# Expert weights moved in 128 KB pieces, one at a time, under the ODE stage of a conv and attention hybrid

## The chip, the cores and the metric

One Trainium2 chip, one core. The metric is the device time of one execution in microseconds; lower is better. The kernel drives TensorE (PE), VectorE (DVE), ScalarE (ACT), GpSimd (POOL) and the DMA engines; transfers are issued from the queues of SyncE (SP) and POOL.

## What is computed

Input x is 4 x 128 x 16 x 32 in float32. Four layers follow one another: two attention blocks over the 512 tokens of each image; an attention over the batch and then a neural ODE; a dilated window attention; a mixture of 8 experts (top 2) whose linear layers are KAN layers, that is a SiLU base and eight B-splines per input. Two parts matter here.

The ODE takes the first token of each image and makes 511 Runge-Kutta steps, one after the other, of a network with two hidden layers of 512:

```
h = tanh(y @ W1.T + b1); h = tanh(h @ W2.T + b2); f(y) = h @ W3.T + b3
k1 = f(y); k2 = f(y + dt/2*k1); k3 = f(y + dt/2*k2); k4 = f(y + dt*k3)
y <- y + dt*(k1 + 2*k2 + 2*k3 + k4)/6
```

The experts need their spline weights multiplied by scalers, for each of 8 experts and three layers:

```
spline = einsum('nic,oic->no', b_splines(x), spline_w * scaler[..., None])
```

## The kernel before

The program consists of five stages in a row, each with its own blocks for the five queues: `global_attention`, `batch_attention`, `flow` (the ODE), `window_attention` and `experts`. The product of spline weights and scalers doesn't depend on x. So it is made ahead: expert 7 in the first stage, experts 0 to 6 under the ODE, and the scaled weights are kept in DRAM (`w12_scaled`, `w3_scaled`), from which `experts` reads them (L1351, L1355).

In `flow`, weights W2 and W13 (the product of the third and the first layer) are split into float16 parts, and a step consists of four evaluations of two products each. `product` (its matmuls are recorded on L842) writes 48 matmuls of 128 x 128 by 128 x 4; ScalarE applies tanh to the sums in PSUM (L925 and L932, twice, for a float16 and a float32 copy), VectorE makes the low parts with a scan (L993) and seeds PSUM again (L1002, L1005, L1008, L1018), and GpSimd collects (L798 to L811). Every engine waits for another within the step. The 511 steps are 7 rounds (`Fori`) of UN = 73 unrolled steps; at the end of a round all engines meet, and semaphores are cleared.

The preparation of an expert's weights runs under a round. The class `ExpertWeights` has one set of tiles in SBUF: `first` [128, 2, 9, 256] and `second` [128, 2, 9, 128] in float32, and the scalers. SP's queue loads the set with nine transfers (L1050 to L1055: for each of the first two layers 1024 KB of spline, 128 KB of base and 128 KB of scaler weights, then the same for the third layer), waits for `ew_scaled`, stores it with two (2304 KB on L1081, 1152 KB on L1082), waits for both stores and goes on with the next expert. VectorE scales the set in 52 half parts (L1072, L1075, L1077), one in each of the steps 4 to 55 of a round, in the second evaluation, between the seed of p1 and the scans of the second layer. Ahead of the first of them, in step 4, it waits for all nine loads. The loads of the first round are issued at the start of the stage, behind the stage's own weights (L771); those of the later rounds after the stores, in the round before.

Of the kernel before, what the change touches and what calls it, by code (L numbers as in the profile page):

```python
# [23 lines left out]
C = 128  # L24
# [9 lines left out]
FF = 256  # L34
NB = 8
NF = NB + 1
# [15 lines left out]
class Signals:  # L52
# [3 lines left out]
    def __init__(self, nc, stage):  # L56
        self.nc, self.stage, self.sem, self.per, self.n = nc, stage, {}, {}, {}
# [636 lines left out]
def flow(nc, t):  # L694
# [14 lines left out]
    with ExitStack() as ctx:  # L709
        def sb(name, shape, dt=F32):  # L710
            return ctx.enter_context(nc.sbuf_tensor(name, shape, dt))

        sg = Signals(nc, "flow")
# [9 lines left out]
        def wait(eng, name, n, w):  # L723

            sg.wait(eng, name, w * step[name] + n)

        def turn(eng):

            eng.wait_ge(sg.sem["ready"], 2)
            eng.drain()  # L730
# [8 lines left out]
        third, minus, twice, base = sb("third", [P, NV]), sb("minus", [P, NV]), sb("twice", [P, NV]), sb("base", [P, NV])  # L739
# [13 lines left out]
        raw = ExpertWeights(sb, "f")  # L753
# [14 lines left out]
        @block.sync  # L768
        def _(sp):
            for dst, src in loads:  # L770
                sg.up(sp.dma_start(dst, src), "fl_loads", 16)  # L771
            for e in range(STEPS // UN):
                raw.load(sp, t.dram, e, sg, "ew_load")
                sg.wait(sp, "ew_scaled", e + 1)
                raw.store(sp, t, e, sg, "ew_store")
                sg.wait(sp, "ew_store", 16 * ExpertWeights.STORES * (e + 1))

        @block.gpsimd
        def _(pool):
# [164 lines left out]
        def _(dve):  # L944
# [46 lines left out]
            def low(H, h, L, layer, e, n, w):  # L991
                wait(dve, f"h{layer}", 2 * (G * e + n + 1), w)
                sg.up(dve.tensor_tensor_scan(flat(cols(L, GROUPS[n])), flat(cols(H, GROUPS[n])), flat(cols(h, GROUPS[n])), -1.0, ALU.mult, ALU.add), f"lo{layer}")  # L993

            with dve.Fori(0, STEPS // UN) as i:
                turn(dve)
                for w in range(UN):
                    for e in range(4):
                        for n in range(G):
                            low(H1, h1, L1, 1, e, n, w)  # L1000
                        before = r[:, (e + 3) % 4, :]
                        sg.up(dve.tensor_copy(mb(before), sums(p1)), "copied")  # L1002
                        wait(dve, "copied", e + 1, w)
                        if e < 3:
                            seed = dve.scalar_tensor_tensor(out=sums(p1), in0=mb(r[:, 3, :]), scalar=(1.0 / 3.0, 1.0 / 3.0, 1.0 / 6.0)[e], in1=mb(hb[:]), op0=ALU.mult, op1=ALU.add)  # L1005
                        else:
                            wait(dve, "base", 6, w)
                            seed = dve.scalar_tensor_tensor(out=sums(p1), in0=mb(r[:, 2, :]), scalar=2.0, in1=mb(base[:]), op0=ALU.mult, op1=ALU.add)  # L1008
                        sg.up(seed, "seed1")
                        if e == 1 and 4 <= w < 4 + 2 * ExpertWeights.PARTS:  # L1010
                            if w == 4:
                                dve.wait_ge(sg.sem["ew_load"], i * (16 * ExpertWeights.LOADS) + 16 * ExpertWeights.LOADS)
                            ins = raw.scale_half(dve, (w - 4) // 2, w % 2)
                            if w == 3 + 2 * ExpertWeights.PARTS:
                                sg.up(ins, "ew_scaled")
                        for n in range(G):
                            low(H2, h2[:, e], L2, 2, e, n, w)
                        sg.up(dve.tensor_copy(sums(p2), mb(b2s[:])), "seed2")  # L1018
# [17 lines left out]
class ExpertWeights:  # L1036


    LOADS, STORES, PARTS = 9, 2, 3 * NB + 2

    def __init__(self, sb, n):
        self.first, self.second = sb(f"raw12_{n}", [P, 2, NF, FF]), sb(f"raw3_{n}", [P, 2, NF, C])
# [2 lines left out]
    def load(self, eng, dram, e, sg, loaded):  # L1045
        first, second = self.first, self.second
        whole = lambda n: dram[n][e]
        halves = lambda n: whole(n).rearrange("p (k x) -> p k x", k=2)
        for w in range(2):
            sg.up(eng.dma_start(first[:, w, 0:NB, :].rearrange("p c o -> p (c o)"), whole(f"spline{w + 1}")), loaded, 16)  # L1050
            sg.up(eng.dma_start(first[:, w, NB, :], whole(f"base{w + 1}")), loaded, 16)
            sg.up(eng.dma_start(self.s12[:, w, :], whole(f"scaler{w + 1}")), loaded, 16)
        sg.up(eng.dma_start(second[:, :, 0:NB, :].rearrange("p k c o -> p k (c o)"), halves("spline3")), loaded, 16)
        sg.up(eng.dma_start(second[:, :, NB, :], halves("base3")), loaded, 16)
        sg.up(eng.dma_start(self.s3[:], halves("scaler3")), loaded, 16)  # L1055

    def scale(self, dve, n):
        first, second = self.first, self.second
        if n < 2 * NB:
            x = first[:, n % 2, n // 2, :]  # L1060
            return dve.tensor_tensor(x, x, self.s12[:, n % 2, :], ALU.mult)
        if n < 3 * NB:
            x = second[:, :, n - 2 * NB, :]
            return dve.tensor_tensor(x, x, self.s3[:], ALU.mult)
        x = (first if n == 3 * NB else second)[:, :, NB, :]
        return dve.tensor_scalar(x, x, 0.5, None, ALU.mult)
# [751 lines left out]
```

## Time and profile before

| | us |
|---|---|
| median of 3 runs | 7892.87 |
| lowest and highest run | 7875.75 and 7894.28 |
| the profiled execution's own time | 7864.81 |
| its span, first to last instruction | 7863.0 |
| busy in the span: PE, DVE, ACT, POOL | 7113.7, 3692.3, 3045.9, 1245.4 |

All times in the rows are counted from the span's start. The `flow` stage lasts from about 838 to 6657 us. A row of waits gives who waited for whom, the us in total, the number of times and the longest; "issue" as releaser means that the profile shows nothing that the engine waited for. A row of the timeline gives start, duration, engine, line, operation and tiles, and in brackets the idle time before it with what ended it. SPq is the DMA queue of SyncE.

### The profile page before, as it was taken

To read this page: it belongs to the slowest core of one execution; us is meant where nothing else is said; L and a number is where in the kernel's file an instruction comes from. 1 tells how busy PE (TensorE), PEld (TensorE's weight loads), DVE (VectorE), ACT (ScalarE), POOL (GpSimd) and SP (SyncE) were. 2 spreads that over 40 slices of the span, in tenths; PEclk is the share of its full clock that TensorE was granted. 3 is DMA by queue.
4 is the path that set the end of the run, shared out by engine and by line. 5 is a ranking of instruction groups with operands and counts; after the bars stand their busy time and mean duration, and the time that the engine had idled before them with its cause. 6 is when DMAs were issued, how large, how long until landed. Compare 5 with 4: busy or idle time off the path is not lost. (4 is left out here: it accounts for less than half of the span.)

```text
span 7863.0 us, 452418 instructions
## 1 busy us (share of the span) xinstructions
PE 7113.7 (90%) x201621; PEld 6454.8 (82%) x201621; DVE 3692.3 (47%) x16941; ACT 3045.9 (39%) x18260; POOL 1245.4 (16%) x5237
## 2 busy tenths in 40 slices
PE   8896699999999999999999999999999998547886
PEld 3231599999999999999999999999999997436775
DVE  5344444444444444344444444444444443539997
ACT  2232233333333333333333333333333332328886
POOL 1000122112212222122212221222112221010001
PEclk7685555555555555555555555555555555668887
DMA  1000000100010000100010001000100000012332
GB/s 48 0 1 20 32 5 5 43 5 5 5 43 5 5 5 11 37 5 5 5 43 5 5 5 43 5 5 5 43 5 5 5 23 6 0 48 112 117 118 82
DMA packets 45133, 189.84 MB, mean 24 GB/s; under 512 B 7155, under 2 KB 27318, under 8 KB 33030
## 3 DMA queue, kind: packets, MB, share of 16 engines
q1 hardware_dynamic: 38662, 145.18, 4.8%
q8 instruction: 1583, 25.94, 1.4%
q0 software_dynamic: 4480, 15.38, 0.6%
q14 instruction: 408, 3.34, 0.1%
HBM read 122.93 MB, written 37.62 MB: 20 GB/s over the span
## 5 line engine op out<-in xcount | busy, mean ns | idle before, releaser
L842 PE MATMUL p<-H,W 128*128 128x4 f16 x130816 | 5324.2, 167 | 70.9 <-ACT h L925 30.3
L842 PEld LDWEIGHTS p<-H,W 128*128 128x128 f16 x130816 | 4918.9, 105 | 92.5 <-issue 35.5
L993 DVE TENSOR_TENSOR_SCAN L<-H,h 128x24 f16<-128x24 f16 x8176 | 1694.6, 208 | 3245.7 <-ACT h L925 1910.8
L842 PE MATMUL p<-L,W2D 128*128 128x4 f16 x32704 | 2122.0, 168 | 60.4 <-issue 55.3
L842 PE MATMUL p<-L,W13D 128*128 128x4 f16 x32704 | 2111.5, 168 | 15.8 <-issue 13.4
L842 PEld LDWEIGHTS p<-L,W2D 128*128 128x128 f16 x32704 | 1743.5, 104 | 81.1 <-issue 62.4
L842 PEld LDWEIGHTS p<-L,W13D 128*128 128x128 f16 x32704 | 1742.4, 104 | 28.3 <-issue 19.5
L925 ACT ACTIVATE H<-p 128x8 f16<-128x8 f32 x4088 | 758.0, 186 | 1854.6 <-PE p L842 1854.5
L932 ACT ACTIVATE H<-p 128x8 f16<-128x8 f32 x4088 | 759.4, 186 | 1810.9 <-PE p L842 1736.6
L925 ACT ACTIVATE h<-p 128x8 f32<-128x8 f32 x4088 | 724.3, 177 | 4.4
L932 ACT ACTIVATE h<-p 128x8 f32<-128x8 f32 x4088 | 719.3, 176 | 0.0
L802 POOL TENSOR_TENSOR twice<-r 128x16 f32<-128x16 f32 x511 | 110.2, 216 | 2479.6 <-DVE r L1002 2479.6
L1439 PE MATMUL e_ph<-e_FX,e_W 128*128 128x256 f32 x1656 | 385.5, 396 | 89.8 <-DVE e_FX L1635 89.8
L1439 PEld LDWEIGHTS e_ph<-e_FX,e_W 128*128 128x128 f32 x1656 | 330.5, 200 | 143.3 <-issue 94.2
L809 POOL TENSOR_TENSOR outer<-h 128x16 f32<-128x16 f32 x511 | 118.1, 231 | 1389.7 <-ACT h L932 1389.7
L1018 DVE COPY p<-b2s 128x16 f32<-128x16 f32 x2044 | 330.1, 162 | 0.0
L509 DVE TENSOR_REDUCE nmq<-pA 128x1 f32<-128x512 f32 x256 | 169.7, 686 | 292.1 <-PE pA L272 271.9
L1005 DVE SCALAR_TENSOR_TENSOR p<-r,hb 128x16 f32<-128x16 f32 x1533 | 280.7, 183 | 52.6
L1002 DVE COPY r<-p 128x16 f32<-128x16 f32 x2044 | 303.4, 148 | 0.0
L408 ACT ACTIVATE PT<-pC 128x512 f32<-128x512 f32 x256 | 143.2, 598 | 403.5 <-PE pC L282 403.4
L1454 PE MATMUL e_po<-e_F,e_W 128*128 128x256 f32 x828 | 205.7, 402 | 41.3 <-DVE e_F L1635 41.3
L1454 PEld LDWEIGHTS e_po<-e_F,e_W 128*128 128x128 f32 x828 | 159.8, 199 | 76.7 <-DVE e_F L1635 56.1
(378 smaller groups left out, 4817.2 us busy)
## 6 DMA issues: line engine op xcount, KB each, us to landing
e_W<-w_scaled SPq DMA_DIRECT2D x23, 2304.0 KB
e_W<-w_scaled SPq DMA_DIRECT2D x23, 1152.0 KB, 5.3
raw_f<-in_spline SPq DMA_DIRECT2D x21, 1024.0 KB, 6.8
w_scaled<-raw_f SPq DMA_DIRECT2D x7, 2304.0 KB, 8.9
w_scaled<-raw_f SPq DMA_DIRECT2D x7, 1152.0 KB, 11.1
raw<-in_spline POOLq DMA_DIRECT2D x3, 1024.0 KB, 7.0
rows_in<-zeros POOLq DMA_DIRECT2D x4, 768.0 KB, 11.8
e_xs<-rows_in SPq DMA_DIRECT2D x12, 256.0 KB, 5.7
```

Of the source, the lines that this page charges most:

```text
L408: sg.up(act.activation(PT[u % 8][:], pC[(UNITS * n + u) % 3][:], ACT.Exp), "prob")
L509: sg.up(dve.tensor_reduce(nmq[n % 2][:, j, at:at + 1], pA[(UNITS * n + u) % 3][:], AX.X, ALU.max, negate=True), "a_max")
L809: sg.seq(pool, pool.tensor_tensor(outer[:], h2[:, 0, :, 0], h2[:, 3, :, 0], ALU.add), "hsum")
L842: ins = pe.matmul(out[:, m, 0:B], weights, x, start=False, stop=(left[m] == 0 and n == len(terms) - 1), skip_group_check=True)
L925: sg.up(act.activation(mb(cols(x[:, :, 0], q)), sums(p1[:, q[0]:q[-1] + 1]), ACT.Tanh, scale=factor[c]), "h1")
L932: sg.up(act.activation(mb(cols(x, q)), sums(p2[:, q[0]:q[-1] + 1]), ACT.Tanh, scale=scale), "h2")
L993: sg.up(dve.tensor_tensor_scan(flat(cols(L, GROUPS[n])), flat(cols(H, GROUPS[n])), flat(cols(h, GROUPS[n])), -1.0, ALU.mult, ALU.add), f"l ...
L1002: sg.up(dve.tensor_copy(mb(before), sums(p1)), "copied")
L1005: seed = dve.scalar_tensor_tensor(out=sums(p1), in0=mb(r[:, 3, :]), scalar=(1.0 / 3.0, 1.0 / 3.0, 1.0 / 6.0)[e], in1=mb(hb[:]), op0=ALU.mu ...
L1018: sg.up(dve.tensor_copy(sums(p2), mb(b2s[:])), "seed2")
L1439: ins = pe.matmul(ph[w][n % 2][:, TILE * o:TILE * o + TILE], W12[n % 2][:, w, f, P * o:P * o + P], FX[m % 2][:, f, TILE * (n % 2):TILE * ( ...
L1454: ins = pe.matmul(po[:, 0:TILE], W3[n % 2][:, o, f, :], F2[:, f, o, :], start=(at == 0 and o == 0), stop=(f == NB - 1 and o == 1))
```

## The change

Under the ODE, SP's queue calls `load_slowly` and `store_slowly` in place of `load` and `store`. `load_slowly` cuts an expert's raw weights into 30 pieces of 128 KB (each basis of a spline by itself, the bases and the scalers as before), `store_slowly` cuts the scaled ones into 27 of 128 KB, and ahead of each piece SP waits until the one before it has landed. The order of loads, scaling and stores, their bytes and places in SBUF and DRAM, and the first stage's expert 7 stay as they were; VectorE's wait in step 4 counts 30 loads in place of nine.

```diff
             for e in range(STEPS // UN):
-                raw.load(sp, t.dram, e, sg, "ew_load")
+                raw.load_slowly(sp, t.dram, e, sg, "ew_load")
                 sg.wait(sp, "ew_scaled", e + 1)
-                raw.store(sp, t, e, sg, "ew_store")
-                sg.wait(sp, "ew_store", 16 * ExpertWeights.STORES * (e + 1))
+                raw.store_slowly(sp, t, e, sg, "ew_store")
...
                             if w == 4:
-                                dve.wait_ge(sg.sem["ew_load"], i * (16 * ExpertWeights.LOADS) + 16 * ExpertWeights.LOADS)
+                                dve.wait_ge(sg.sem["ew_load"], i * (16 * ExpertWeights.SLOW_LOADS) + 16 * ExpertWeights.SLOW_LOADS)
...
+    SLOW_LOADS = 3 * (NB + 2)
...
+    def load_slowly(self, eng, dram, e, sg, loaded):
+        def piece(dst, src):
+            sg.wait(eng, loaded, sg.n[loaded])
+            sg.up(eng.dma_start(dst, src), loaded, 16)
+
+        whole = lambda n: dram[n][e]
+        halves = lambda n: whole(n).rearrange("p (k x) -> p k x", k=2)
+        for w in range(2):
+            for c in range(NB):
+                piece(self.first[:, w, c, :], whole(f"spline{w + 1}")[:, FF * c:FF * c + FF])
+            piece(self.first[:, w, NB, :], whole(f"base{w + 1}"))
+            piece(self.s12[:, w, :], whole(f"scaler{w + 1}"))
+        for c in range(NB):
+            piece(self.second[:, :, c, :], halves("spline3")[:, :, C * c:C * c + C])
+        piece(self.second[:, :, NB, :], halves("base3"))
+        piece(self.s3[:], halves("scaler3"))
+
+    def store_slowly(self, eng, t, e, sg, stored):
+        def piece(dst, src):
+            sg.wait(eng, stored, sg.n[stored])
+            sg.up(eng.dma_start(dst, src), stored, 16)
+
+        first, second = self.first[:].rearrange("p w c o -> p (w c o)"), self.second[:].rearrange("p k c o -> p (k c o)")
+        for n in range(2 * NF):
+            piece(t.w12_scaled[e][:, FF * n:FF * n + FF], first[:, FF * n:FF * n + FF])
+        for n in range(NF):
+            piece(t.w3_scaled[e][:, FF * n:FF * n + FF], second[:, FF * n:FF * n + FF])
+        sg.wait(eng, stored, sg.n[stored])
```

## Rows read from the trace of the kernel before

**Rows 1.** The page: span, TensorE, GB/s in 40 slices, the queue of code.

```profile
span 7863.0 us, 452418 instructions
PE 7113.7 (90%) x201621; PEld 6454.8 (82%) x201621; DVE 3692.3 (47%) x16941; ACT 3045.9 (39%) x18260; POOL 1245.4 (16%) x5237
...
GB/s 48 0 1 20 32 5 5 43 5 5 5 43 5 5 5 11 37 5 5 5 43 5 5 5 43 5 5 5 43 5 5 5 23 6 0 48 112 117 118 82
...
q8 instruction: 1583, 25.94, 1.4%
```

**Rows 2.** Waits of TensorE from 880 to 6640 us: total us, times, longest.

```profile
PE p L842 <- issue: 98.4, 179, 3.8
```

**Rows 3.** Timeline of TensorE, 1497.5 to 1525 us, its instructions after a wait.

```profile
1506.91 0.27 PE L842 MATMUL p<-L,W2D 128*128 128x4 f16 x4 [3.54 <-issue]
...
1516.90 0.51 PE L842 MATMUL p<-H,W 128*128 128x4 f16 x13 [2.53 <-issue]
...
1522.85 0.27 PE L842 MATMUL p<-L,W2D 128*128 128x4 f16 x4 [2.19 <-issue]
```

**Rows 4.** Windows: length, PE, PEld, DVE, ACT, POOL busy, clock, DMA share, GB/s.

```profile
1497.00:1523.00 26.00, 17.74 (x618) 17.42 (x615) 7.74 (x47) 6.33 (x51) 3.16 (x14) 0.50 0.74 290
...
sum 177.00, PE 123.85 PEld 121.67 DVE 53.31 ACT 44.65 POOL 21.97; mean PE 17.69 PEld 17.38 DVE 7.62 ACT 6.38 POOL 3.14
...
1550.00:1690.00 140.00, 138.53 (x4879) 137.48 (x4877) 58.93 (x357) 50.94 (x408) 28.11 (x125) 0.50 0.02 5
```

**Rows 5.** Waits of TensorE, 1498 to 1510 us, and 6425 to 6446 us.

```profile
PE p L842 <- issue: 3.5, 1, 3.5
...
PE p L842 <- issue: 4.2, 2, 3.8
```

**Rows 6.** DMA queues (packets, MB, share): 1498 to 1523 us; calm 1570 to 1595 us.

```profile
q1 hardware_dynamic: 1840, 7.47, 76.2%
q8 instruction: 4, 0.07, 1.0%
...
q8 instruction: 7, 0.11, 1.9%
```

**Rows 7.** Timeline of SP's queue: issue time, duration, line, tiles.

```profile
843.94 0.43 SPq L1050 DMA_DIRECT2D raw_f<-in_spline  x1
...
1498.16 0.36 SPq L1081 DMA_DIRECT2D w_scaled<-raw_f  x1
1498.56 0.43 SPq L1082 DMA_DIRECT2D w_scaled<-raw_f  x1
1509.65 0.34 SPq L1050 DMA_DIRECT2D raw_f<-in_spline  x1
```

**Rows 8.** DMA issues: KB each, median us to landing; last row tile e_xs, 256 KB.

```profile
w_scaled<-raw_f SPq DMA_DIRECT2D x7, 1152.0 KB, 11.1
...
rows_out<-e_ys SPq DMA_DIRECT2D x23, 128.0 KB, 1.8
raw_f<-in_base SPq DMA_DIRECT2D x21, 128.0 KB, 6.5
...
out_x<-stream SPq DMA_DIRECT2D x4, 256.0 KB, 2.2
...
DMA to landing us min/median/max: 2.9/5.7/6.8
```

**Rows 9.** Timeline: TensorE's first matmul of the stage; VectorE's seeds before scaling.

```profile
848.38 0.58 PE L851 MATMUL p<-stream,ones 128*128 128x4 f32 x2 [12.46 <-DMA b<-in_L_ffn_b]
...
931.60 0.18 DVE L1005 SCALAR_TENSOR_TENSOR p<-r,hb 128x16 f32<-128x16 f32 x1
...
1754.70 0.18 DVE L1005 SCALAR_TENSOR_TENSOR p<-r,hb 128x16 f32<-128x16 f32 x1
```

**Rows 10.** Waits of SP's queue: the end of its block in this stage.

```profile
SPq L709 <- PEq L709: 216.7, 1, 216.7
```

**Rows 11.** Windows, a loaded one, columns as in rows 4.

```profile
1512.00:1514.00 2.00, 2.00 (x78) 2.00 (x76) 0.95 (x6) 0.56 (x5) 0.00 (x0) 0.50 0.96 394
```

**Rows 12.** DMA queue, 1500 to 1501 us, in the store.

```profile
q1 hardware_dynamic: 16, 0.29, 72.0%
```

## Prediction

> **What bounds the kernel now.** I read the page first. TensorE is busy for 90% of the span, and the stretch that matters, some 5750 of 7863 us, is the ODE stage, where the 40 slices of the span show 5 GB/s moved, except for single ones that jump to 32 or 43 [rows 1]. Each of the 511 steps is a chain of small products, tanh and scans in which every engine waits for another, so any delay of TensorE is a delay of the end. The page's chain that ended last covers only the expert stage and says nothing of this one.
>
> Second, the list of who waited for whom on TensorE between 880 and 6640 us: TensorE waited 98.4 us for nothing that the profile names ("issue"), in 179 pieces of up to 3.8 us [rows 2]. Third, where these sit. Around 1500 us, exactly where one expert's scaled weights are written back and the next one's raw weights fetched, TensorE stands still three times, for 3.54, 2.53 and 2.19 us, with "issue" as releaser [rows 3]. There are seven such places: six with a store and the following load, and a last one with a store alone. The table of windows gives their price without any releaser: in 177 us of the seven, TensorE is busy 123.85 us; in a calm stretch it is busy 138.53 of 140 us, 98.95%, at the same granted clock of 0.50 (1.2 GHz) [rows 4]. At that share the seven would hold 175.1 us of work, so **51.3 us** are lost in them. The list of waits over the same places adds up to 51.5 us in 13 short windows, of which the first and the last are shown [rows 5]. Two independent readings agree.
>
> Why TensorE stands still: the DMA table of 25 us around such a place counts 4 packets of kind "instruction", a calm 25 us counts 7 [rows 6]. The page has 1583 of them on q8 with 25.94 MB, 16.4 KB each [rows 1], and a calm stretch thus takes one every 3.6 us: the loop is unrolled over 73 steps, so its code is read all the time. While 7.47 MB of weights pass, code comes late, and TensorE runs dry. It ran on for 5 us after the first store was issued (from 1498.16 us to 3.54 us before 1506.91 [rows 3, 7]), so it isn't the memory port that is short but the supply of code that arrives behind a deep queue of data.
>
> **What the change does, part by part.** The bytes stay the same: 30 loads and 27 stores of 128 KB against nine loads and two stores. The order of the SP queue stays: store of expert e, its completion, load of the next. Each of the 57 now waits for the one before. No engine but SP issues anything new, and nothing is queued behind SP in this stage but its own block's end.
>
> *Time of a piece.* Before shows single transfers on SP's queue with nothing waiting behind them: 128 KB stored takes 1.8 us from issue to landing, 256 KB stored 2.2 us, 256 KB loaded 2.9 us at the least [rows 8]. After the last landing SP issues again at once: the second store issued at 1498.56, with 11.1 us to landing, is followed by an issue at 1509.65 [rows 7, 8]. So I take 1.8 us for a stored piece and, halving the size below the 2.9 us load by the 0.4 us that the two store rows differ by, 2.5 us for a loaded piece; 1.8 and 2.9 us are the ends. The base rows, 128 KB as well, take 6.5 us [rows 8], but those stand behind a megabyte of spline weights, which a piece no longer does. The Trainium skill ("DMA: Bandwidth & Descriptors", sections "Anatomy of one DMA" and "Rules for kernel authors") speaks against small transfers: it wants 1 MiB or more in each, and its fit of 2.0 us plus size over 436 GB/s makes 2.3 us of a piece, an estimate; at that price the 57 pieces would be 131 us of transfer per expert and the sum below would stay as it is.
>
> *First group.* The stage's own weights are issued first and hold TensorE until 848.38 us; the first raw load is issued at 843.94 us [rows 7, 9]. The first piece lands at about 848.5, the other 29 follow: 848.5 + 29 x 2.5 = 921 us. VectorE comes to its wait for them after the seed at 931.60 us, in step 4 of the first round [rows 9]. That is 10 us of cover; the break-even piece is (931.6 - 848.5)/29 = 2.87 us. With 2.9 us VectorE would be late by 1 us: cost 0 to 1 us, taken as 0. Behind that wait on VectorE stand the second layer's low-part scans, for which TensorE waits, so a late load would be paid in full.
>
> *The six later groups.* Store and load of a group: 27 x 1.8 + 30 x 2.5 = 124 us from 1498 us, so done at about 1622; VectorE asks for them at 1754.7 us [rows 9]. Cover 132 us; break-even 256.6/57 = 4.5 us a piece. The last group has 27 stores, 49 us, against 216.7 us that SP waits at the end of its block after both long ones have landed [rows 10]. Cost nothing; if the cover were gone the price is in the second rival.
>
> *What goes away.* The 51.3 us of the seven places. In 124 us of a group, the data are now in the engines for only 57 x 0.33 us (128 KB at the 394 GB/s of a loaded window [rows 11]) = 19 us, in crumbs of 0.33 us instead of 10 us on end. Code that is asked for then waits for a crumb at most. The row for what lateness TensorE bears: in the store, code kept TensorE running for some 5 us while packets queued, far above 0.33 us. Below: none of the stall comes back, 51 us gained. Above: every one of the 124/3.6 = 34 code packets of a group is late by a whole crumb and TensorE has no reserve: 34 x 0.33 x 7 = 79 us lost. By the time a crumb is in flight (19 of 124 us, 15%) it would be 79 x 0.15 = 12 us; with the reserve, near nothing. I take 1 us. What is late next after the stalls: nothing that the profile shows; the step goes back to its chain of products, tanh and scans.
>
> Sum against the profiled execution: 7864.81 - 51.3 + 1 = 7814.5 us. That execution lies 28 us under the median of the three runs, 7892.87, which is itself near their top (7875.75 to 7894.28). Timed runs are what is asked for, so I subtract the same 50 us from the median: **7843 us**.
>
> **The rivals.**
> *The lateness is spread, not removed.* The stalls follow the bytes, not the depth of the queue: each piece holds up code a little, and 57 x 7 small delays add up to what thirteen long ones did. For it: the bytes are the same, and even the calm stretch has tiny issue waits (98.4 - 51.5 = 47 us over the stage [rows 2, 5]), so the reserve is sometimes used up. Against: 5 us of work in front of the first stall. For the gain to vanish, 51/79 = 65% of all code packets would have to meet a whole piece with no reserve. Time: 7893 us, within the 0.3% (24 us) that a measurement of this kernel can tell from no change. The Trainium skill ("DMA: Bandwidth & Descriptors", "Queues, rings and completion order") says that an engine alternates between queues packet by packet; by that, code would always wait for one packet of data, in either kernel, and this rival would gain ground. The fall from 7 to 4 code packets in 25 us, with 8 us lost, fits a wait much longer than one packet of the store, 16 of which keep the 16 engines 72% busy in 1 us, 0.72 us each [rows 12].
>
> *Slower: a piece takes over 4.5 us.* Place: VectorE's wait for the load in step 4 of every round. At 5 us a piece the first group is 848.5 + 145 - 931.6 = 62 us late, the six others 57 x 5 - 256.6 = 28 us each; 62 + 170 - 51 = 181 us, 8074 us. It decides from 4.5 us a piece, where the first group alone costs 47 us and eats the gain. For it: 6.5 us for 128 KB in the loads of before. Against: that row is queueing; 1.8 to 2.9 us alone.
>
> *The pieces hold up code each time* (the 79 us bound, 28 us net): 7921 us, slower.
>
> That the transfers aren't slowed at all can't be: each piece waits for the count of the one before.
>
> **How the numbers follow.** Chances: stalls gone 0.79, spread 0.14, long pieces 0.05, each packet held up 0.02. So faster by over 0.3% 0.79, within it 0.14, slower 0.07. The forecast's own range: from the profile's 7814.5 less 15 us for a lower run of before, 7800, to the median less half of the gain, 7868. To leave no more than 2 in 10 out, I reach a part of the way into the spread case: 7800 to 7882 us.
>
> **What would show it.** Right: TensorE's issue waits between 880 and 6640 us fall from 98.4 to some 47 us with none above 3 us outside the turns of the loop; GB/s in the slices after a store becomes flatter; 57 issues per group at 1.8 to 2.5 us distance; VectorE's first scaling still near 932 us; no wait on the load. Wrong: VectorE waits for the load at step 4 (long pieces), or issue waits stay near 98 us in many more and shorter ones (spread). If the stall isn't late code at all but the memory's load, steps under the pieces would be longer throughout, each by a little.

## The result and the profile after

The changed kernel takes 7870.08 us (median of 22 runs, 7836.38 to 7886.63) against 7898.61 us (22 runs): the ratio is 0.9966, 95% interval [0.9951, 0.9981], some 27 us less, between 15 and 39. The ratio is a little beyond the 0.3% that were taken as the bound, though its interval reaches back over it, and the gain is about half of the 50 us forecast.

The spans of the two profiled executions say the opposite at first sight: 7863.0 us before, 7873.2 us after. The queue of SP shows why they can't be used: the batch attention's first weights, issued before any changed line runs, go out at 693.75 us before and at 716.86 us after. These 23 us belong to the first stage, where the granted clock from 300 to 500 us was 0.68 in one execution and 0.58 in the other; over all traces of this study that issue lies between 682 and 722 us, with or without the change. So the two are compared within the ODE.

TensorE's waits from 880 to 6640 us in the changed kernel (releaser, total us, times, longest):

```profile
PE p L841 <- issue: 75.3, 237, 1.3
PE p L841 <- ACT h L924: 31.6, 7, 6.7
```

Against [rows 2], the total fell by 23 us, not by 51, and the longest from 3.8 to 1.3 us, but there are 58 waits more. The 19 waits of over 2 us at the seven places are gone, and something small has come.

The page's 40 slices of GB/s and its DMA issues (KB each, median us to landing):

```profile
GB/s 48 0 0 20 31 5 5 23 25 5 5 11 36 5 5 5 43 5 5 5 43 5 5 5 38 10 5 5 31 16 5 5 22 6 0 45 114 117 117 82
...
w_scaled<-raw_f SPq DMA_DIRECT2D x189, 128.0 KB, 1.7
raw_f<-in_spline SPq DMA_DIRECT2D x168, 128.0 KB, 2.6
```

A slice is 197 us, wider than the 135 us that a group now takes, so the slices hide most of the flattening. The pieces land in 1.7 us (stored) and 2.6 us (loaded); 1.8 and 2.5 had been taken.

SP's queue at the first group of the rounds, merged by tile (start, time from the first to the last issue):

```profile
1522.54 50.10 SPq L1080 DMA_DIRECT2D w_scaled<-raw_f  x27
1574.04 19.42 SPq L1062 DMA_DIRECT2D raw_f<-in_spline  x8
...
1656.74 0.34 SPq L1062 DMA_DIRECT2D raw_s_f<-in_scaler  x1
```

27 stores in 50 us, 30 loads in 85 us, some 114 us before VectorE asks for the set (it makes its seed in step 4 of that round at 1773.76 us). In the first round the last load is issued at 942.67 us, and VectorE makes its seed, which precedes the wait, at 955.98 us, in step; no wait on a load appears anywhere. Where the time is now shows in the windows (columns as in [rows 4]): stores from 1526 to 1552 us, loads up to 1617 (the window from 1565 us still holds 8 us of stores), calm from 1660.

```profile
1526.00:1552.00 26.00, 25.68 (x900) 25.35 (x898) 10.59 (x65) 9.25 (x74) 5.23 (x24) 0.50 0.22 71
1565.00:1591.00 26.00, 24.84 (x865) 24.48 (x863) 10.41 (x63) 8.87 (x72) 4.51 (x20) 0.50 0.21 60
1591.00:1617.00 26.00, 24.80 (x854) 24.22 (x852) 10.20 (x62) 8.72 (x72) 4.75 (x22) 0.50 0.20 52
...
1660.00:1690.00 30.00, 29.81 (x1057) 29.65 (x1055) 12.63 (x78) 11.00 (x88) 6.78 (x30) 0.50 0.02 5
```

Under the stores TensorE is busy 98.8% of the time, as in calm; under the loads 95.5%. TensorE's instructions after a wait, in the loads:

```profile
1599.91 0.27 PE L841 MATMUL p<-L,W13D 128*128 128x4 f16 x4 [0.24 <-issue]
1607.68 0.27 PE L841 MATMUL p<-L,W2D 128*128 128x4 f16 x4 [0.27 <-issue]
1611.97 0.27 PE L841 MATMUL p<-L,W13D 128*128 128x4 f16 x4 [0.52 <-issue]
1619.74 0.27 PE L841 MATMUL p<-L,W2D 128*128 128x4 f16 x4 [0.28 <-issue]
```

They come 3.9 to 4.3 us apart or at twice that: the spacing of the code packets [rows 6]. In the loads of this group 8 of 23 code packets are followed by a wait of a quarter to half a microsecond, where before three in a group were followed by one of 2 to 4 us.

That TensorE waits for code, which the prediction had only inferred, can be read from the landing times of the 16.4 KB code packets (q8) in the two traces. Every one of the 179 issue waits before and of the 237 after ends 1.1 to 1.7 us after such a packet has landed; of moments taken at random, 16 in 100 lie so behind a landing. The landings are 3.7 us apart on average. At the 19 long waits they are 5.8 to 7.6 us apart, and the wait is what exceeds 3.6 to 4.1 us. The late packets don't take longer (0.9 to 1.0 us each in front of the three waits of [rows 3], 1.1 us as a rule); they start late.

**A measure for this.** GpSimd's last add of a step (`hist_h`) marks the steps. Before, around the first group:

```profile
1482.81 0.22 POOL L811 TENSOR_TENSOR hist_h<-both,inner 128x16 f32 x1 [0.19 <-POOL both L810]
1494.06 0.22 POOL L811 TENSOR_TENSOR hist_h<-both,inner 128x16 f32 x1 [0.19 <-POOL both L810]
1508.73 0.22 POOL L811 TENSOR_TENSOR hist_h<-both,inner 128x16 f32 x1 [0.19 <-POOL both L810]
1524.67 0.22 POOL L811 TENSOR_TENSOR hist_h<-both,inner 128x16 f32 x1 [0.19 <-POOL both L810]
1536.19 0.22 POOL L811 TENSOR_TENSOR hist_h<-both,inner 128x16 f32 x1 [0.19 <-POOL both L810]
```

One step takes 14.7 us, the next 15.9, a common one 11.1. I call "the places" the time of the intervals 53 to 71 between these marks, counted from 0 in each of the seven rounds, in which the transfers run, less 19 calm intervals each; a calm step is the mean of the intervals 7 to 52 of the same trace. (Interval 53 is step 54 where a round's steps are counted from 0.) Before: 56.0 us, near the 51.3 and 51.5 us of the prediction's two readings. After: 23.9 us. Starting both stretches one step earlier changes these sums by about 3 us at most.

### The profile page after: what moved, and what is told of

Same layout as the page of the kernel before. It is cut to its first block and busy times, and to the rows that moved or that the text cites. A ratio compares the mean times of both kernels' runs of the same rounds, so it can differ in the third digit from the quotient of the medians.

```text
span 7873.2 us, 452752 instructions
## 1 busy us (share of the span) xinstructions
PE 7147.8 (91%) x201621; PEld 6460.0 (82%) x201621; DVE 3685.5 (47%) x16941; ACT 3037.6 (39%) x18260; POOL 1241.9 (16%) x5237
```

## The experiments

Places and ratios of all the kernels; in a row with several numbers each is another trace or timing, on a chip of its own.

| kernel | places, us | ratio to before, 95% interval |
|---|---|---|
| before | 56.0; 57.1; 60.4 | 0.9995 [0.9978, 1.0012] against itself |
| the change | 23.9; 20.8; 20.1; 21.0 | 0.9966 [0.9951, 0.9981]; untimed; 0.9986 [0.9966, 1.0006]; 0.9949 [0.9930, 0.9968] |
| stores in pieces only | 41.2; 17.4; 29.7 | 0.9924 [0.9901, 0.9947]; 0.9955 [0.9935, 0.9975]; 0.9952 [0.9934, 0.9971] |
| loads in pieces only | 61.1 | 0.9977 [0.9963, 0.9990] |
| pieces without waits | 39.1 | 0.9968 [0.9955, 0.9981] |
| no transfers | 9.9 | 0.9933 [0.9915, 0.9951] |
| large transfers, small packets | 52.4 | untimed |
| nine loads in turn | 22.6 | 0.9972 [0.9955, 0.9989] |
| loads of 64 KB | 15.6; 21.3 | 0.9972 [0.9954, 0.9989]; 0.9928 [0.9909, 0.9947] |

**One half of the change at a time.** Stores only:

```diff
-                raw.load_slowly(sp, t.dram, e, sg, "ew_load")
+                raw.load(sp, t.dram, e, sg, "ew_load")
...
-                                dve.wait_ge(sg.sem["ew_load"], i * (16 * ExpertWeights.SLOW_LOADS) + 16 * ExpertWeights.SLOW_LOADS)
+                                dve.wait_ge(sg.sem["ew_load"], i * (16 * ExpertWeights.LOADS) + 16 * ExpertWeights.LOADS)
```

> Only the stores in 27 pieces one at a time, loads in nine large transfers again. Theory (late code; the stored pieces cost nothing, the loaded ones hold code up a little): of some 51 us of issue waits in the seven places the store's part, about 25 us (3.3 to 3.8 us each), is gone, the load's part of 2.2 to 5.2 us each stays, and the steps right after the loads are no longer 0.45 us longer. ODE steps from the first to the last collected sum: some 5711 us against 5735.6 before. Rival (the whole gain of the change is chance in other stages): no stall longer or shorter than before, 5736 us.

Loads only:

```diff
-                raw.store_slowly(sp, t, e, sg, "ew_store")
+                raw.store(sp, t, e, sg, "ew_store")
+                sg.wait(sp, "ew_store", 16 * ExpertWeights.STORES * (e + 1))
```

> Only the loads in 30 pieces one at a time, stores in two large transfers. Theory: the one long wait of 3.3 to 3.8 us per store stays; the load's waits of 2 to 2.5 us are replaced by nine or so waits of 0.2 to 0.6 us at the code packets, some 4 us per round, so that cutting the loads gains next to nothing: ODE steps about 5731 us. Rival (pieces cost nothing in either direction and the missing gain is elsewhere): 5709 us.

TensorE's waits around the first group, first with stores in pieces only (the loads are issued from 1580.90 us), then with loads in pieces only:

```profile
1581.13 0.27 PE L841 MATMUL p<-L,W2D 128*128 128x4 f16 x4 [0.27 <-issue]
1587.07 0.27 PE L841 MATMUL p<-L,W13D 128*128 128x4 f16 x4 [2.17 <-issue]
1593.28 0.51 PE L841 MATMUL p<-H,W 128*128 128x4 f16 x13 [2.52 <-issue]
```

```profile
1504.17 0.27 PE L842 MATMUL p<-L,W2D 128*128 128x4 f16 x4 [4.09 <-issue]
```

Each half removes its own long waits and leaves the other's. With the stores cut the last round, which has a store alone, costs 1.5 us instead of 6.3 (6.1 and 3.6 in the other traces of before); with only the loads cut the places stay as before, 61.1 us. So the stores carry the gain and cutting the loads trades two long waits for many short ones. The timings of both halves gave more than their places do: 0.9924 is 60 us where the places fell by 15, and 0.9977, with an interval below 1, is 18 us where they didn't fall; the granted clocks at the end of this section account for part of both. The absolute times of the ODE (5756.5 and 5782.4 us) miss their forecasts by 45 and 51 us, of which 25 and 29 come from calm steps, 11.08 us on the chip of the first trace and 11.13 and 11.14 here; from here on only differences within a trace or a chip count.

**Pieces, but no wait between them.**

```diff
-            sg.wait(eng, loaded, sg.n[loaded])
...
-            sg.wait(eng, stored, sg.n[stored])
```

> All 57 pieces of 128 KB, but without the wait between them (27 stores in a row, 30 loads in a row). Theory (depth of the queue ahead of code): the long waits are back, 3 us and more, since SP issues a piece every 0.45 us and the queue fills; ODE steps about 5730 us. Rival (size of the packets: an engine alternates between queues, so 1 KB packets let code pass however many are queued): no wait above 1.3 us, ODE steps as after, 5723 us or less.

Measured: no wait above 1.4 us, places 39.1 us, ratio 0.9968. The expected return of the long waits didn't come. But the run doesn't decide between depth and packet size, for no depth came about: SP issued the 27 stores over 22 us, one per 0.8 us, and a piece still landed in 2.2 us. Loads were issued faster, 30 in 20 us, and landed in 2.9 us.

**Depth with small packets.** The transfers stay large and are issued without waits between them (10 loads and 4 stores in place of 9 and 2), but the tiles' rows are padded, so that nothing longer than 1 KB is contiguous in SBUF:

```diff
-        self.first, self.second = sb(f"raw12_{n}", [P, 2, NF, FF]), sb(f"raw3_{n}", [P, 2, NF, C])
+        self.first, self.second = sb(f"raw12_{n}", [P, 2, NF, FF + 16])[:, :, :, 0:FF], sb(f"raw3_{n}", [P, 2, NF, C + 16])[:, :, :, 0:C]
...
```

> The kernel before with its large transfers (10 loads, 4 stores, all issued at once), but rows of the tiles in SBUF padded by 16 elements, so that they move in packets of 1 KB and 512 bytes instead of 18, 9, 8 and 4 KB. Depth theory (code stands behind all data queued ahead): the long waits of 2 to 4 us stay, 50 us in all. Packet theory (code gets its turn between packets): no wait above 1.5 us, and the places cost under half of the 51 us.

The DMA queues from 1520 to 1545 us in it (packets, MB, share), and TensorE's waits there:

```profile
q1 hardware_dynamic: 8383, 6.70, 82.7%
q8 instruction: 4, 0.07, 1.0%
```

```profile
1528.90 0.27 PE L842 MATMUL p<-L,W2D 128*128 128x4 f16 x4 [2.72 <-issue]
1534.03 0.27 PE L842 MATMUL p<-L,W13D 128*128 128x4 f16 x4 [1.36 <-issue]
1544.56 0.27 PE L842 MATMUL p<-L,W2D 128*128 128x4 f16 x4 [3.24 <-issue]
```

8383 data packets instead of 1840 [rows 6], the same 4 code packets, long waits of 2.7 and 3.2 us, and places of 52.4 us. What counts is how much data is under way ahead of code, not the size of the packets that the trace counts. Deep queues and busy DMA engines came together, 76.2% in the kernel before [rows 6] and 82.7% here, so these two aren't told apart.

**No transfers at all.** Only the first set is loaded, and its scaling runs on in each round. The kernel leaves out the scaled weights of experts 0 to 6: their unscaled ones are copied in DRAM in the first stage and used instead.

```diff
-            for e in range(STEPS // UN):
-                raw.load_slowly(sp, t.dram, e, sg, "ew_load")
-                sg.wait(sp, "ew_scaled", e + 1)
-                raw.store_slowly(sp, t, e, sg, "ew_store")
+            raw.load_slowly(sp, t.dram, 0, sg, "ew_load")
+            sg.wait(sp, "ew_scaled", STEPS // UN)
...
```

> No weights are moved in the ODE but the first set of raw weights; VectorE scales that one set seven times, and the experts compute with unscaled weights of experts 0 to 6, which are copied in DRAM in the first stage (that makes the first stage other than before, so only the ODE's steps are compared). Theory: all long waits gone, the steps 53 to 66 as long as the others, 11.05 to 11.1 us; issue waits 880 to 6640 us near 47 us; ODE steps about 5684 us. Rival (the missing 20 us of gain don't come from the pieces): the same as after, some 5720 us.

The places cost 9.9 us, the floor and also the noise of the measure: before lies 46 to 51 us above it, the change 10 to 14. The issue waits are 63.3 us, not the 47 expected, and the ODE takes 5721.6 us, 38 more than forecast, 21 of them from calm steps of 11.12 us.

**Both kernels on one chip, unchanged, untimed.**

> The kernel before once more, so that steps are compared on one chip. Both theories (pieces hold code up; the calm steps just differ): three waits of 2.2 to 3.8 us per group again and 50 to 56 us in all above the calm steps; by the first theory the calm steps (7 to 53 of a round) are as long as in the next run, within 0.03 us, by the second they are 0.04 us shorter than those of the change.

> The changed kernel once more. Theory (loaded pieces hold code up): steps 57 to 66 are 0.35 to 0.5 us longer than the calm ones, 3 to 4 us a round, the stores cost under 1 us a round, and the ODE is 25 to 30 us shorter than in the run of the kernel before on the same chip. Rival (calm steps are longer with the change): the ODE is some 13 us shorter.

The ODE, from the first to the last step, fell from 5785.0 to 5729.9 us, 55 us, of which 36 are in the places (57.1 to 20.8) and 18 in calm steps of 11.164 against 11.128 us. In the first pair of traces it was the other way round, 11.082 before and 11.126 after, and the ODE fell by 12.8 us for 32 us less in the places. So calm steps differ by execution and chip, to either side. Both runs agree with the first theory on the places, but not on the ODE, which fell by 55 us where 25 to 30 were expected: single spans are no measure of a change this small.

**Which transfer holds code up.** The change with 100 extra pieces from step 8 on, of another kind in each round, one at a time:

```diff
+            def more(e):
+                spline = t.dram["spline1"][e]
+                for n in range(100):
+                    c = slice(FF * (n % NB), FF * (n % NB) + FF)
+                    dst, src = {1: (xtra[:, 0, :], spline[:, c]), 2: (xtra[:, 0, :], xtra[:, 1, :]),
+                                3: (t.xdram[:, 0, :], spline[:, c]), 4: (t.xdram[:, 0, :], xtra[:, 1, :]),
+                                5: (xwide[0:16, :], spline[16 * (n % NB):16 * (n % NB) + 16, :]),
+                                6: (xtra[:, 0, 0:16], spline[:, 16 * n:16 * n + 16])}.get(e, (None, None))
...
```

> The changed kernel with 100 extra pieces, one at a time, from step 8 on, of another kind in each round: none; DRAM to SBUF 128 KB (128 rows of 1 KB); SBUF to SBUF 128 KB; DRAM to DRAM 128 KB; SBUF to DRAM 128 KB; DRAM to SBUF 128 KB as 16 rows of 8 KB; DRAM to SBUF 8 KB (128 rows of 64 bytes). If it is reading DRAM beside the code that costs, the 1st and 3rd kinds lengthen their some 20 steps by 0.4 us and the 2nd and 4th don't; if it is writing into SBUF, the 1st and 2nd; if it is any piece at the moment of a code packet, all of 128 KB alike. Stored pieces cost near nothing in all theories so far.

The windows of that kernel, one per round, in this order of kinds: none; DRAM to SBUF; SBUF to SBUF; DRAM to DRAM; SBUF to DRAM; DRAM to SBUF in rows of 8 KB; DRAM to SBUF of 8 KB (columns as before):

```profile
1020.00:1250.00 230.00, 227.21 (x7990) 225.18 (x7987) 100.06 (x602) 83.04 (x666) 46.46 (x206) 0.50 0.02 5
1840.00:2060.00 220.00, 207.42 (x7163) 203.59 (x7160) 89.94 (x542) 74.45 (x596) 41.51 (x184) 0.50 0.21 55
2680.00:2900.00 220.00, 209.53 (x7225) 205.57 (x7223) 90.43 (x544) 74.98 (x601) 41.94 (x186) 0.50 0.17 54
3520.00:3740.00 220.00, 204.57 (x7097) 201.41 (x7094) 89.08 (x537) 73.72 (x591) 41.99 (x186) 0.50 0.17 49
4350.00:4500.00 150.00, 146.13 (x5065) 143.78 (x5061) 63.21 (x381) 52.88 (x424) 30.03 (x133) 0.50 0.22 74
5180.00:5400.00 220.00, 206.79 (x7141) 202.95 (x7139) 89.21 (x539) 74.16 (x594) 42.13 (x187) 0.50 0.17 49
6010.00:6150.00 140.00, 137.53 (x4814) 136.08 (x4811) 60.54 (x364) 49.98 (x402) 28.03 (x124) 0.50 0.07 9
```

TensorE is busy for 98.8% with none, 97.4% with stored pieces and 98.2% with the 8 KB ones, but for 93.0 to 95.2% with the four others. Their steps take 11.72 to 11.89 us, against 11.0 to 11.2 in the same rounds once the extra pieces have passed: 0.5 to 0.9 us a step, and 0.17 us a loaded piece (0.79 us over 21 steps, in which some 95 pieces pass). All three hypotheses fall: copies within DRAM cost as much as loads, so it isn't writing into SBUF; copies within SBUF do too, so it isn't reading DRAM; and the stored pieces, of the same size and at a higher rate, don't. Each kind ran in one round of one trace. What spares code under a store stays open.

**Sizes of loaded pieces.** Nine loads one at a time, and 60 of 64 KB, those of the first round all at once (in each, stores as in the change):

```diff
+            piece(first[:, w, 0:NB, :].rearrange("p c o -> p (c o)"), whole(f"spline{w + 1}"))
...
```

> Stores in pieces as in the change; the nine loads keep their sizes of 1024 and 128 KB but go one at a time. Depth theory: a megabyte holds code up for about 2.6 us, so single waits of up to 1.5 us or so are seen, and the places cost between the change's 22 and the 38 us of nine loads at once. If what matters is only that transfers don't overlap, they cost 22 us or less.

```diff
+                for h in range(2):
+                    piece(self.first[:, w, c, C * h:C * h + C], whole(f"spline{w + 1}")[:, FF * c + C * h:FF * c + C * h + C])
...
```

> Stores as in the change; loads in 60 pieces of 64 KB one at a time (the first round's 60 without waits, so that VectorE isn't late in step 4). If the residual cost of loaded pieces goes with their bytes, the places cost 22 us again, spread over about 11 steps; if it goes with their number, some 40 us; if a smaller piece lets code pass within TensorE's reserve, under 12 us, and this beats the change by 10 us.

with, on the same chip, stores in pieces only and the change, as above:

> Stores in pieces, loads large, timed again in five rounds, beside the change itself on the same chip, since the first timing (ratio 0.9924) gave more than its own trace explains. Theory (by the steps 53 to 65 of the rounds, the sum above calm steps: before 57, the change 22, this kernel 38 us): ratio near 0.9976, slower than the change by some 16 us. Rival (cutting the loads costs more than it saves, and this kernel is the better one): ratio near 0.993, faster than the change by 20 us or more.

> The change itself, timed again. Theory: steps 53 to 65 some 22 us above calm ones in all, ratio 0.9955 (35 us less than before). Rival of the prediction (nothing comes back, 50 us): ratio 0.9937.

Nine loads in turn cost 22.6 us with single waits of up to 2.7 us, the change 20.1 us, the 64 KB pieces 15.6 us, stores alone 17.4 us. All lie within 7 us, and no two of the four intervals are apart: here this kernel's timing can't rank them. The 0.9986 of the change is above what its places give: 37.7 us less than the mean of before, 0.9952 of the 7843.49 us on this chip, which lies outside the interval; hence the last four runs.

**Four kernels on one chip, with a control: before, the change, stores only, loads of 64 KB.**

> The kernel before against itself, with a profile on the same chip as the next three: its ratio is 1 within its interval, and shows what the timing can tell. Steps 53 to 71 of the rounds above calm ones: 55 to 58 us in all by the theory of late code, as in two traces so far.

> The change on that chip. Theory (35 us less in the places, nothing given back elsewhere): places 20 to 24 us, ratio near 0.9956. Rival (a further 10 to 20 us are given back where the steps don't show it, outside the rounds or in longer calm steps): places 20 to 24 us but ratio 0.9975 or above, with calm steps at least 0.03 us longer than those of the kernel before on the same chip.

> Only the stores in pieces, on that chip. Theory: the load's part is the same whether cut or not, within 15 us, so the ratio is within 0.002 of the change's. Rival (the better kernel, as its two timings 0.9924 and 0.9955 suggest beside 0.9966 and 0.9986): 0.002 or more below the change's.

> Loads of 64 KB, stores of 128 KB, on that chip. Theory (a smaller piece holds a code packet up for less): places 12 to 18 us, ratio 5 to 10 us under the change's, 0.9945 to 0.995; the timing may not tell it from the change.

TensorE's issue waits over the ODE, before and then the change, on that chip:

```profile
PE p L842 <- issue: 114.3, 227, 4.1
```

```profile
PE p L841 <- issue: 77.2, 244, 1.1
```

The control gives 0.9995. The change's places fell from 60.4 to 21.0 us, its ODE from 5750.6 to 5714.4 us, and its ratio is 0.9949: 39, 36 and 40 us. Calm steps are alike (11.110 and 11.116 us), so within the ODE nothing is seen to be given back, and the rival as it was put, with longer calm steps, falls. Stores alone came out at 0.9952, level with the change, as the theory has it; the earlier lead of that kernel (0.9924) wasn't repeated against the change on one chip by more than the intervals (0.9955 beside 0.9986). The 64 KB loads have the lowest ratio, 0.9928, and were below the change on both chips, but their places, 21.3 us, are no lower here.

**The granted clock of each timed run.** Every run of the later timings has its mean granted clock on record, from 0.558 to 0.565, and this clock goes with most of the spread. In all traces the ODE's steps ran at 0.50 (1.2 GHz), so these differences belong to other stages. On the chip of the 0.9986 the kernel before took 7802 and 7813 us at 0.565 and 7843 to 7855 us at 0.560. A straight line through all runs of a chip, with one slope for all its kernels, gives 9 to 10 us for 0.001. At equal clock the change is 20 us below the kernel before on that chip (95% interval 15 to 24) and 24 us on the chip of the 0.9949 (16 to 31), and the two timings agree. A shorter ODE itself raises the mean clock, which makes these gains too small by 2 to 3 us. Stores alone are 26 and 25 us below the kernel before on these two chips, and 28 (18 to 37) on the first, instead of 60; loads alone are 7 us below (1 to 14). The 64 KB loads stay below the change, by 7 us (2 to 13) and 16 us (6 to 25), and TensorE's issue waits in the steps of the places are 7.6 us lower in both pairs of traces. That they beat the change is likely; that it is the smaller pieces is not shown by the places.

## Why the prediction was right and where it was wrong

The places, the cause and the sign were right. The stalls at the seven places are TensorE short of code while data are queued ahead: each long wait ends when a late code packet has landed, and without the transfers the places fall to 9.9 us. The stall goes with the queue's depth, as the prediction had it: shallow queues end the long waits, small packets at full depth don't (52.4 us). The Trainium skill ("DMA: Bandwidth & Descriptors", "Queues, rings and completion order") has an engine take turns between queues packet by packet, a packet being some 9 to 17 descriptors as a rule and 64 at most. A wait of 3.24 us is far more than one of the packets that the trace counts: one engine moves some 68 of them in that time, an estimate from 8383 in 25 us on 16 engines. Whether that is one packet in the sense of the Trainium skill or several, no run here shows.

The terms of time for the pieces held: 1.7 and 2.6 us, cover of some 11 us in the first round and 110 to 117 us in the later ones, no wait on a load. The fit of the Trainium skill ("DMA: Bandwidth & Descriptors", "Anatomy of one DMA"), which is for transfers issued from GpSimd while these go out on SP's queue, had given 2.3 us, an estimate; the traces lie on both sides of it. The rival of pieces over 4.5 us had no part in it.

**The step that failed** is the last term, "What goes away": what comes back was taken as 1 us, on the ground that TensorE has a reserve far above the 0.33 us of a piece. It measured 20.1 to 23.9 us in four traces of the change, all but a few of them under the loaded pieces, 3 to 4 us a group; 10 to 14 of them are above what the places cost without transfers. The ground was wrong. In front of the 19 long waits TensorE ran on for 5.0 to 5.5 us after the last code packet had landed, so the 5 us of the prediction are a packet's way into use and its work, not time to spare. Packets land 3.7 us apart anyhow, and a wait begins once the spacing exceeds 3.6 to 4.1 us: the reserve is under half a microsecond. The list of [rows 2] had the sign of it: 47 us of tiny issue waits in the calm stretches, so that code comes just in time as a rule and any further delay counts at once. The rival of a spread lateness, given 0.14, is thus true for the loads and false for the stores. The loss found, 20 to 24 us, lies between the two values worked out for it, 12 us by the share of time and 79 us at most; the 10 to 14 us above the floor are close to the first. The steps under the loaded pieces are longer by a little throughout, which the prediction named as a sign of the memory's load in place of late code. But TensorE's issue waits in these steps, each behind a landing of code, add up to 19 of the 23.9 us, above their rate in the calm steps.

With that term the sum is 57.8 us (mean of three traces) less 21.5 (mean of four), 36 us. The three timings, weighted by their intervals, give 0.9966 [0.9956, 0.9976], 27 us with 19 to 35. On the one chip where all was measured together both give 36 to 40 us. One timing made the gain 11 us (0.9986) and another 40. The medians of the same runs differ by 21 and 37 us, and at equal clock the two give 20 and 24 us, 2 to 3 more with the correction named above, so most of the disagreement is spread between runs. Some 10 us between these gains and the 36 us of the places stay open.

## What to carry to other kernels

This unrolled loop reads its code all the time, a packet every 3.7 us, through the engines that move its data; where "issue" waits gather around bulk transfers, look at the packets of code before and in the burst. A store that has slack is cheaply cut into pieces one at a time; here that took away nearly all of its stall, while cutting loads into 128 KB only turned long waits into short ones of about the same sum. Before calling a small delay hidden, look for waits in the calm stretch: where there are some, there is next to no reserve. Before comparing times that differ by 0.3%, look at the granted clock of each run.

## What the runs showed of the hardware

In this loop TensorE's issue waits are waits for code: each of them, 179 in one kernel and 237 in the other, ended 1.1 to 1.7 us after a 16.4 KB code packet had landed. Under single 128 KB transfers, one at a time, TensorE's supply of code suffered in the one trace that tried them with DRAM to SBUF (in rows of 1 KB or of 8 KB), SBUF to SBUF and DRAM to DRAM, 93.0 to 95.2% busy, and hardly with SBUF to DRAM, 97.4% busy, at the highest rate of all, 74 GB/s; without extra transfers it was 98.8%. The first stage, which isn't changed, took 682 to 722 us from execution to execution, so a span alone can't show 30 us in this kernel; 0.001 more of mean granted clock went with 9 to 10 us less. And the calm steps of one and the same program differed by chip and execution from 11.02 to 11.13 us in the change, which over 511 steps is 56 us, more than the change itself.
